# Two moved pieces of set-up work in a fused two-layer kernel: the first sequence's keys, and the layer norm of the second chunk of rows

### What does this kernel compute?

```python
x = x + attn0(layernorm(x))
x = x + scan0(layernorm(x))
# layer 1, attention
q = split_heads(x_n @ Wq) + pos
k = split_heads(x_n @ Wk) + pos
v = split_heads(x_n @ Wv)
scores = where(causal, q @ k.T * 128 ** -0.5, -max)
x = x + (softmax(scores) @ v).merge_heads() @ Wo
# layer 1, experts
x_n = layernorm(x)
w = topk_routing(sigmoid(x_n @ gate_w.T) + gate_bias)
y = sum_e w[:, e] * ((silu(x_n @ We_gate[e]) * (x_n @ We_up[e])) @ We_down[e])
x = x + y + shared_expert(x_n)
```

### Which lines change?

Six things are moved; no arithmetic is added or left out.

- VectorE adds the first sequence's positions before the statistics of the fourth block of rows, not after them.
- The low parts of the first sequence's q and k are made by VectorE (`low_keys`), right after those statistics, not by GpSimd.
- Two of the first group's four transfers are issued by GpSimd, not by ScalarE, with a semaphore of their own.
- The statistics and the variance of chunk 1 are made by VectorE in groups 2 and 3 of the 15th sequence (b = 14), not between the first units of chunk 0. GpSimd's `rstd_chunk(1)` goes to group 0 of the last sequence.
- The normalised rows of chunk 1 are written by VectorE in group 3 of the last sequence, ahead of `normalise_o` for its first half.
- TensorE's first gate matmuls stand before, not after, `probs_values` of group 2 of the last sequence.

```diff
--- before.py
+++ after.py
@@ -201,6 +201,7 @@
         ro_mm, ro_tanh, ro_tr, ro_x = (sem(n) for n in ("ro_mm", "ro_tanh", "ro_tr", "ro_x"))
         t_norm, t_tr, t_hi, t_lo, v_mm, v_cp = (sem(n) for n in ("t_norm", "t_tr", "t_hi", "t_lo", "v_mm", "v_cp"))
         k_set, m_zero, v_set, pos_cp = (sem(n) for n in ("k_set", "m_zero", "v_set", "pos_cp"))
+        km_first = sem("km_first")
         km = [sem(f"km{g}") for g in range(GROUPS)]
         qk_mm, qk_pos, qk_hi, qk_lo, s_mm, s_max, m_tr, q_shift = (
             sem(n) for n in ("qk_mm", "qk_pos", "qk_hi", "qk_lo", "s_mm", "s_max", "m_tr", "q_shift"))
@@ -527,6 +528,8 @@
                     if due(b, gr, "masked"):
                         pool.wait_ge(f_pick, 1)
                         g.tensor_tensor(ft1, ft1, fsig, ALU.mult).then_inc(f_mask, 1)
+                    if last and gr == 0:
+                        rstd_chunk(1)
                     if isinstance(b, int) and b == B - 2:
                         down_rest(gr)
                     if last and gr > 0:
@@ -537,7 +540,9 @@
             rstd_tiles(0, 1, slice(0, 4))
             clear_keys(0, 3)
             clear_keys(1, 5)
-            low_parts(0, 0)
+            pool.wait_ge(qk_lo, 2)
+            for j in (2, 3):
+                pool.dma_start(*spread_head(0, j, 0)).then_inc(km_first, 16)
             clear_keys(2, 8)
             clear_keys(3, 8)
             rstd_tiles(1, 2, slice(4, 8))
@@ -590,9 +595,7 @@
                         if u == PREP["masked"]:
                             masked_scores(c + 1)
 
-            units(0, range(2), False)
-            rstd_chunk(1)
-            units(0, range(2, 3), False)
+            units(0, range(3), False)
             for k in range(7, len(DOWN_STAGES)):
                 down_rest(k)
             units(0, range(3, AHEAD), False)
@@ -752,11 +755,6 @@
             act.wait_ge(v_set, 3)
             values(0, 0)
             tanh_out(7)
-            act.wait_ge(qk_hi, 2)
-            act.wait_ge(qk_lo, 2)
-            act.wait_ge(k_set, 5)
-            for j in (2, 3):
-                act.dma_start(*spread_head(0, j, 0)).then_inc(km[0], 16)
             split_sequence(1)
             act.wait_ge(ld_cb, 16)
             mask_first(1)
@@ -993,7 +991,9 @@
 
             def scores_first(b, gr):
                 n = b * GROUPS + gr
-                pe.wait_ge(km[gr], 64 * (b + 1))
+                if begins(b) and gr == 0:
+                    pe.wait_ge(km_first, 32)
+                pe.wait_ge(km[gr], 64 * (b + 1) - (32 if gr == 0 else 0))
                 keys = KM[gr].rearrange("p (j k) -> p j k", k=256)
                 dst = PS[:, 0:512].rearrange("p (j k) -> p j k", k=128)
                 if not begins(b) or gr > 0:
@@ -1296,11 +1296,11 @@
                             turn_weights(c + 1)
                     down(c, u - 4)
 
-            probs_values(15, 2, 1)
             pe.wait_ge(gu_split, 3 * 3 + 2)
             pe.wait_ge(f_rows, 2)
             pe.wait_ge(s_max, 3 * GROUPS * B)
             gate(0, 0).then_inc(e_gate, 1)
+            probs_values(15, 2, 1)
             gate(0, 1).then_inc(e_gate, 1)
             pe.wait_ge(prob, GROUPS * B)
             up(0, 0)
@@ -1425,6 +1425,12 @@
 
 
             cht = Chain(dve, t_stats)
+
+            def low_keys():
+                for m, (low, high) in enumerate(((1024, 0), (768, 256))):
+                    dve.wait_ge(qk_hi, 1 + m)
+                    v.tensor_tensor(HL[0][:, low:low + 256], QKF[0][:, (1 - m) * 256:(2 - m) * 256],
+                                    HL[0][:, high:high + 256], ALU.subtract).then_inc(qk_lo, 1)
 
             def add_out(i):
                 dve.wait_ge(ro_tr, i + 1)
@@ -1739,10 +1745,15 @@
                         if due(b, gr, step):
                             dve.wait_ge(pv_mm, GROUPS * b + gr - 1)
                             prepare_first(step)
+                    if last and gr == 3:
+                        prepare(1, "normalise")
+                        prepare(1, "normalise_more")
                     if gr == 3:
                         normalise_o(b, 0, par)
                     elif gr == 1 and not first:
                         normalise_o(b - 1, 1, 1 - par)
+                    if isinstance(b, int) and b == B - 2 and gr >= 2:
+                        prepare(1, "stats" if gr == 2 else "variance")
                     for step in FIRST_STEPS:
                         if due(b, gr, step):
                             prepare_first(step)
@@ -1760,9 +1771,10 @@
             lo_sequence(0)
             out_stats(2)
             add_out(3)
-            out_stats(3)
             dve.wait_ge(pos_cp, 64)
             positions(0, 0)
+            out_stats(3)
+            low_keys()
             add_out(4)
             out_stats(4)
             norm_sequence(1)
@@ -1815,17 +1827,14 @@
                             elif two:
                                 prepare(c + 2, step)
 
+            dve.wait_ge(pv_mm, GROUPS * B - 1)
             product(0, 0)
-            prepare(1, "stats")
             normalise_o(15, 1, 1)
             product(0, 1)
-            prepare(1, "variance")
             product(0, 2)
             add_o(15)
             product(0, 3)
-            prepare(1, "normalise")
             product(0, 4)
-            prepare(1, "normalise_more")
             with dve.Fori(0, CHUNKS - 2) as c:
                 units(c, range(AHEAD, UNITS), True)
                 units(c + 1, range(AHEAD), True)
```

### Where does the old version spend its time?

How to read it: one execution, slowest core, us unless ns; L and a number is a source line. 1 busy time by engine, 2 the same in 40 slices (tenths; PEclk the granted TensorE clock), 3 DMA queues, 4 the chain that set the end, 5 groups by cost and what they waited for, 6 DMA issues and landing times.

```text
span 927.9 us, 19248 instructions
## 1 busy us (share of the span) xinstructions
PE 885.8 (95%) x5228; PEld 697.6 (75%) x5228; DVE 746.9 (80%) x1625; ACT 554.5 (60%) x909; POOL 572.1 (62%) x672
## 2 busy tenths in 40 slices
PE   3888799999999999999999999999999999999998
PEld 2666577777777777787887887887887887888886
DVE  5886867888888977898798798798798798796664
ACT  0344366777776777655656656656655656655554
POOL 6121675565566678676667567567567567566665
PEclk9999789999999999999999999999999999999999
DMA  9200224333333333344334434334334334344431
GB/s 346 90 0 1 35 38 59 52 55 50 54 49 56 52 56 100 111 129 125 122 122 132 122 123 132 119 124 135 116 123 135 119 123 132 123 130 125 135 126 57
DMA packets 65567, 93.57 MB, mean 101 GB/s; under 512 B 11088, under 2 KB 30672, under 8 KB 65264
## 3 DMA queue, kind: packets, MB, share of 16 engines
q1 hardware_dynamic: 65432, 92.89, 36.6%
q10 hardware_dynamic: 88, 0.10, 0.1%
HBM read 77.15 MB, written 3.15 MB: 87 GB/s over the span
## 4 chain that ended last, share of the span: by engine, by line
PE 87%; DVE 5%; ACT 3%; POOL 2%; issue 1%; DMA 1%; SPq 0%; ACTq 0%; POOLq 0%; DVEq 0%
PE PS L855 7%; PE PS L856 7%; PE PS L857 6%; PE PT L855 6%; PE PT L857 6%; PE PT L856 6%; PE PB L1272 6%; PE PB L1274 6%; PE PB L1271 6%; PE PS L1018 4%; PE PB L1054 3%; PE PT L1041 3%; PE PT L1043 3%; PE PS L1001 2%; PE PS L1020 2%; PE PB L1058 1%
## 5 line engine op out<-in xcount | busy, mean ns | idle before, releaser
L1794 DVE TENSOR_TENSOR BUF<-PS,CWB 128x512 f32<-128x512 f32 x256 | 175.4, 685 | 82.7 <-ACT PS L789 80.6
L789 ACT ACTIVATE PS<-PS 128x512 f32<-128x512 f32 x256 | 149.1, 582 | 144.0 <-PE PS L857 143.1
L1476 DVE TENSOR_REDUCE PRS<-PS 128x2 fp32r<-128x512 f32 (+1 forms) x192 | 128.8, 686 | 23.6 <-PE PS L1001 15.2
L1802 DVE TENSOR_TENSOR BUF<-BUF,PT 128x512 f32<-128x512 f32 x192 | 131.9, 687 | 9.8
L563 POOL TENSOR_TENSOR PRX<-BUF,PRX 128x512 fp32r<-128x512 f32 x64 | 83.8, 1309 | 51.9 <-ACT PRX L799 51.6
L563 POOL TENSOR_TENSOR WL<-BUF,WH 128x512 fp32r<-128x512 f32 x64 | 82.8, 1294 | 52.8 <-ACT WH L799 52.6
L563 POOL TENSOR_TENSOR PRY<-BUF,PRY 128x512 fp32r<-128x512 f32 x64 | 83.4, 1302 | 49.6 <-ACT PRY L799 49.6
L681 ACT ACTIVATE BUF<-PT 128x1536 f32<-128x1536 f32 x64 | 92.9, 1451 | 28.3 <-PE PT L1043 28.3
L855 PE MATMUL PS<-YHI,GUH 128*128 (+1 forms) x264 | 104.8, 397 | 0.0
L856 PE MATMUL PS<-YLO,GUH 128*128 (+1 forms) x264 | 103.7, 393 | 0.0
L857 PE MATMUL PS<-YHI,GUL 128*128 (+1 forms) x264 | 103.3, 391 | 0.0
(11 more groups left out here) (373 smaller groups left out, 2199.7 us busy)
## 6 DMA issues: line engine op xcount, KB each, us to landing
CWB<-CWD SPq DMA_DIRECT2D x512, 128.0 KB, 2.8
YLO<-YHI SPq DMA_DIRECT2D x96, 48.0 KB
YLO<-HL SPq DMA_DIRECT2D x94, 48.0 KB
GUW<-gu SPq DMA_DIRECT2D x1, 4224.0 KB, 16.4
WD<-wd SPq DMA_DIRECT2D x1, 2112.0 KB, 21.4
X<-x SPq DMA_DIRECT2D x4, 512.0 KB, 5.9
out<-X SPq DMA_DIRECT2D x8, 256.0 KB, 2.8
YHI<-HL SPq DMA_DIRECT2D x32, 48.0 KB
```

Of the source, the lines that this page charges most:

```text
L789: s.activation(EG[u % 3], EG[u % 3], ACT.Silu).then_inc(e_silu, 1)
L1476: v.tensor_reduce(M2[gr % 2][:, at:at + 32 * (512 // k):32], PS[:, bank * 512:(bank + 1) * 512].rearrange("p (j k) -> p j k", k=k), AX.X, ...
L1794: v.tensor_tensor(SIL[u % 2], EG[u % 3], CW[u % SLOTS], ALU.mult).then_inc(e_act, 1)
L1802: v.tensor_tensor(PRF[u % 4], SIL[u % 2], EU[u % 3], ALU.mult).then_inc(e_prod, 1)
```

### How fast was the old version?

| | before |
|---|---|
| measured time, median of 3 | 929.11 us |
| span of the profiled execution | 927.9 us |
| PE busy | 885.8 us (95%) |
| DVE busy | 746.9 us (80%) |
| ACT busy | 554.5 us (60%) |
| POOL busy | 572.1 us (62%) |
| chain that ended last, share of PE | 87% |
| granted TensorE clock, slices 1 to 4 | 9 tenths or more |
| granted TensorE clock, slice 5 (92.8 to 116.0 us) | 7 tenths |
| granted TensorE clock, slice 6 (116.0 to 139.2 us) | 8 tenths |
| granted TensorE clock, slices 7 to 40 | 9 tenths or more |
| one matmul of 512 columns in fp32r (L855, L856, L857), mean | 390 to 397 ns |

### What happened to the run time?

Change in run time: -0.25%.

The changed kernel took 926.02 us, median of 12 executions (925.42 to 928.99), against 929.12 us for the kernel before, measured beside it (12 executions, 927.34 to 929.8). The ratio is 0.9975, 95% interval 0.9966 to 0.9984: 0.25% faster, 2.3 us by the ratio (the means, 926.57 and 928.88 us, differ by as much) and 3.1 us by the medians. Measured a second time it was 925.49 us against 928.45 us (ratio 0.998, 0.9968 to 0.9993). Executions of either kernel spread over 2.5 to 4.8 us, and one number has to be known to read them: in most of them the mean granted TensorE clock is either 0.993 to 0.996 or 0.985 to 0.990, with a few between. The first sort is about 2 us shorter, in both kernels.

The account below looks back on a forecast made before the run. TensorE (95% busy) was taken as the bound, so its waits count. Terms: -0.2 - 2.0 + 0.5 = -1.7 us, with 35% of 2 us for the clock -2.4; likeliest 2.1 less, 927.0 us, range 924.7 to 928.9.

Parts of the forecast that it names:

- The moved work alone: Sum of the terms without the clock: -0.2 - 2.0 + 0.5 = -1.7 us.
- The first scores: First sequence: scores some 1.2 us earlier, but VectorE's row maxima start near 108.95 as before; 0 to 0.3 us gained.
- The clock: After the idle time before the first scores: a shorter wait may keep TensorE's clock, about 2 us more saved; chance 35%.
- The wait in chunk 0: Expert chunk 0: TensorE's 2.05 us wait for VectorE's normalised rows goes; 2.0 us gained.
- The price in the attention: Sequence 14: statistics of 0.86 and small variance operations, where VectorE has gaps, cost about 0.4 us on the path.
- The last group: Last attention group: four normalisations of about 1.1 us each hold last softmax sums; earlier gate matmuls cover that, about 0.1 lost.
- GpSimd's transfers, the way to slower: First sequence: GpSimd's two transfers land 2 to 3 us later than ScalarE's, scores about 109.5, low clock lasts; 930 us.

### Why the change gained 2 us, and where the prediction was right and wrong

**The main cause** is the wait that the change took out of expert chunk 0. Before, TensorE stood 2.05 us before it could turn (transpose) chunk 1's normalised rows, since VectorE still made them between its products. With them made inside the last attention sequence that wait is gone, and with it some 0.4 us of small ones. Making the variance in the last but one sequence costs 0.86 us. With these moves alone, and the first sequence left as it was, the stretch from the group that pays for the variance to the turn of the rows took 28.33 us against 29.97 before, 1.6 us less. The kernel took 925.77 us against 929.22, of which about 1 us is the clock: in executions of the higher clock it was 925.72 against 928.16. With the moves at the first sequence alone no gain could be measured: 929.67 us, ratio 1.0 (0.9988 to 1.0013); the profiles put 0.3 to 0.5 us on them.

**The size.** The prediction said 2.1 us less, 927.0 us; measured were 926.02 us and 3.1 us less by the medians, 2.3 by the ratio, and 2.0 to 2.1 with the executions sorted by granted clock. The moved work alone was forecast at 1.7 us and the profiles show 1.9 to 2.1 (1.64 around chunk 1's rows, 0.3 to 0.5 at the start): close, but two misses, 0.5 us too little for the wait and 0.46 too little for its price, took each other out. The forecast's other 0.4 us, for the clock, were not earned, so that its 2.1 meets the measured 2.0 to 2.1 is luck. What the medians show above 2.1 goes, as far as the sorting can tell, with the clock of the executions.

**The first scores, forecast at 0 to 0.3 us.** The reasoning was that VectorE's queue had only 1.02 us of slack before the first row maxima and would lose 1.0 of it to the low parts. In the profiles the scores came 1.59 us sooner (1.2 were forecast) and the maxima 0.46: the step held, the size a little low. The two low parts took 0.94 us, but the last operation ahead of the maxima came only 0.65 us later (107.74 to 108.39), since VectorE's two normalisations of 128x128 behind them took 0.59 us and not the 1.00 that they had taken beside GpSimd's low parts. Two runs show the bound. With the first maxima put ahead of a 28-tile variance on VectorE, the next group's scores came 1.07 us sooner (108.95 against 110.02). With the low parts back on GpSimd the keys were 0.45 us later and yet the next group 0.68 us sooner (with the 1.04 us taken off by which that execution was late already), and at the higher clock that kernel took 924.74 us where the changed one took 925.06 to 925.72. So the low parts, as moved, cost more than they brought.

**The clock, forecast as a 35% chance of 2 us more by the change.** This step failed. It took the low clock of one profile of the kernel before as that kernel's own, and a shorter wait as what might cure it. The kernel before itself had the higher mean clock (0.993 and more) in 20 of 44 executions, the changed one in 13 of 24, and a kernel whose instructions up to sequence 14 are those of before was back at full clock by 115 us where the profile of before was not before 123. The 2.3 us by which those two profiles then differ are real, but no run shows them to come from the change: one and the same program has them in some executions and not in others. Nor did a shorter wait keep the clock: with 1.95 us instead of 4.00 before the first scores it was at half there in one profile of the changed kernel, and with 0.43 us instead of 2.56 before the next ones it had fallen all the same. How many executions of either kind a measurement has also moves its median: two measurements of the changed kernel gave 926.02 and 925.49 us, and of the kernel before 929.12, 929.22 and 928.45. The Trainium skill, "TensorE: Matmul & The Clock Gate", section "Part 1: The HAM clock gate", says that the monitor's window is free-running and does not reset when a kernel starts. Executions of one kernel that differ in when the clock comes back are in line with it; what sets the sort was not tried.

**The wait in chunk 0, forecast at 2.0 us.** Right in mechanism, low in size: 2.5 us (from the group after the variance to the turn of the rows, 374.20 - 347.41 = 26.79 us before, 371.81 - 347.50 = 24.31 after). The forecast took the one long wait that the trace names and left out short ones, where VectorE's work for chunk 1 between the products held ScalarE and then TensorE back. Before, ScalarE's third high part of a product waited 0.91 us for VectorE; in the changed kernel 0.20:

```profile
367.02 0.63 ACT L799 ACTIVATE PRY<-BUF 128x512 fp32r<-128x512 f32 x1 [0.91 <-DVE BUF L1802]
```

```profile
366.30 0.64 ACT L797 ACTIVATE PRY<-BUF 128x512 fp32r<-128x512 f32 x1 [0.20 <-DVE BUF L1814]
```

TensorE's matmul behind it came 2.06 us after the projection of the last sequence before (367.74 - 365.68) and 1.83 after (367.67 - 365.84). Another 0.16 us lies at the long wait itself (374.20 - 371.76 = 2.44 us between the starts of the matmuls on either side of it, against 0.23 in the changed kernel).

**The price in the attention, forecast at 0.4 us for statistics and variance.** It was 0.86 us, and unevenly laid. The statistics (0.86 us of VectorE) cost nothing: before, VectorE waited 0.68 us for TensorE right behind their place. The six small operations of the variance stand where VectorE had no wait before its next maxima, and all 0.86 us went into that one group (3.18 to 4.04 us between two of TensorE's score matmuls). The kernel before at these two places, and the two score matmuls:

```profile
341.01 0.69 DVE L1476 TENSOR_REDUCE PRS<-PS 128x4 fp32r<-128x512 f32 x1 [0.68 <-PE PS L1001]
...
344.23 0.48 PE L1001 MATMUL PS<-YLO 128*128 128x512 f32 x1
...
345.01 0.68 DVE L1476 TENSOR_REDUCE PRS<-PS 128x4 fp32r<-128x512 f32 x1
...
347.41 0.44 PE L1001 MATMUL PS<-YLO 128*128 128x512 f32 x1
```

The forecast averaged over gaps instead of looking for the gap behind each place.

**The last group, forecast at 0.1 us lost.** Held: the first gate matmuls fill TensorE's wait, and between the start of the last group and the projection of the last sequence 0.07 us were lost (350.60 to 365.68 before, 350.69 to 365.84 after). One size was wrong on the way: the four normalisations were taken at about 1.1 us each, from a place where two took 2.33 us; here the four took 2.8 us together (355.34 to 358.11), still more than the 1.84 us that VectorE had waited there.

**GpSimd's transfers, the way to slower.** It did not come: GpSimd issued both in 1.44 us from 101.56 (forecast near 101.0; VectorE's low parts had ended at 100.76) and the first scores started at 106.01, 4.45 us after the first issue, against 107.60 - 102.22 = 5.38 with ScalarE's issue. SyncE's transfers, which the same scores need, were issued sooner too (100.85 against 102.22), so not all of this is GpSimd's. Where both were issued at nearly the same time as before (SyncE's at 102.48, GpSimd's at 102.71, with the low parts back on GpSimd), the scores came 4.79 us after GpSimd's first issue.

### What carries over to other kernels?

Work moved off a busy stretch is free only where the engine that takes it waited behind that very place: read the idle time of the next instruction there, not the engine's busy share. When a transfer is brought forward, look for what the waiting engine needs next; here its wait went over from the keys to the row maxima, on the engine that had been given the extra work. And when times of one kernel fall into two sorts, sort all executions by granted clock before differences are taken.

### What did the runs show of the hardware?

With the variance of chunk 1 moved one place further ahead in sequence 14, the step of that group took 4.37 us instead of 4.04. An addition of 128x4 elements on VectorE took 0.98 us there instead of 0.15, and ended together with a subtraction of GpSimd that read and wrote SBUF (342.57 and 342.55). The Trainium skill, "SBUF — State Buffer", section "SBUF: two separate sides", says that a VectorE operation with two SBUF inputs and a GpSimd operation that reads SBUF hold their shared ports exclusively, for the whole instruction. This trace agrees: the small operation ended with its neighbour. In the changed kernel itself the first of the same six operations took 0.31 us and not 0.15, and ended at 344.55, with GpSimd's subtraction at 344.53. A gap on VectorE is thus as long as GpSimd leaves it. That this made all of the difference between 4.37 and 4.04 us was not separated.

TensorE's clock fell to half at the first scores or within about 4 us of them in all eight profiles (ahead of them it had stood idle for 1.87 to 4.00 us), and came back at very different times with the same instructions (by 115 us or not before 123), which was worth 2.3 us of 926. In the changed kernel's first profile it came back and fell a second time between 117 and 119 us; in a profile of the same kernel with one edit 220 us further on it stayed at full speed there (0.67 against 1.00 over 117 to 119 us), with an idle time of 0.6 us ahead of it in both.
